# The second attention's constants computed in the first group's step and kept in DRAM, with later loads issued apart

## The chip, the cores and the metric

One core of a Trainium2 chip. The metric is the device time of one execution in microseconds (us), the median of three runs. Times of single instructions come from one execution that was taken with the hardware profiler.

## What is computed

Two layers over x (4 batches of 1024 rows, 256 wide; the kernel sees 4096 rows): an attention to a context of 77 keys a batch and a mixture of 8 experts with two chosen per row beside a shared feed-forward; then an attention to the same context with 16 equal heads, and a gated feed-forward.

```python
x = x + tanh(g_xattn[0]) * _L0_xattn_ref(layernorm(x), ctx, ctx, mask)
x = x + tanh(g_ffn[0])   * _L0_ffn_ref(layernorm(x), ...)     # experts, top 2 of 8, and a shared part
x = x + tanh(g_xattn[1]) * _L1_xattn_ref(layernorm(x), ctx, ctx, Wq, bq, Wk, bk, Wv, bv, Wo, bo)
x = x + tanh(g_ffn[1])   * _L1_ffn_ref(layernorm(x), w_gate, w_up, w_down)

def _L1_xattn_ref(Q, K, V, ...):
    q, k, v = Q @ Wq + bq, K @ Wk + bk, V @ Wv + bv
    attn = softmax(q @ k.T / sqrt(16), axis=1)                # over the queries
    return tile(attn @ v, 16) @ Wo + bo
```

`K` and `V` of the second attention depend on the context alone. So the kernel folds them with the weights into constants: `kqT` (keys times Wq, 128 x 616 numbers), `kbias` (77 x 4) and `vo` (values times Wo, and in row 96 the bias `bo`: 97 rows of 1024 numbers, 4 KB each).

## The kernel before

**Stages.** The 4096 rows are 8 groups of 512 (`NG`, four tiles of 128 rows each). First, for each group g, `step(g, ...)` runs the first attention of group g between the shared feed-forward and the routing of group g - 1; rows are scattered to DRAM by expert (`scatter`, from GpSimd). Then 71 expert tiles (`step2`), each loaded by `load_tile`, computed, biased by GpSimd (`add_bias`) and stored by `store_tile`. Then three rounds of the shared feed-forward for the halves of groups that were left out before (`late_up`, `late_down`, on inputs `lnT` that were kept in DRAM as `late_rows`), between which the second attention of batch 0 begins: GpSimd gathers the expert rows (`gather`, eight indirect DMAs a group), VectorE adds them (`x2`) and takes statistics (`stats3`), GpSimd makes the inverse deviation (`rstd3`), VectorE the shift (`shift3`), ScalarE normalizes (`norm3`), TensorE transposes (`t3`). Last, the four batches of the second attention and the gated feed-forward.

**Order.** All engines run instruction lists written out by hand and meet in semaphores; each engine works strictly in its own order. All plain DMAs are issued by SyncE (SP) in one order, a wait on SP holds all that follow; indirect DMAs come from GpSimd (POOL).

**Around the change, early.** SP's list opens with the first x, the context, three pieces of the shared weights (`wsh` into `stage`), the context by rows, six small loads, and `load_x(1, 1)`. VectorE's list opens with the statistics of group 0 and of group 1 (`ln1_stats(1, 1, 0)`, which waits for that second x), then the masks, `low_part` of the weights, and `row_max(0)`, on which ScalarE's `softmax(0)` waits. In group 0's step TensorE has no feed-forward yet and fills three places with short dummy matmuls (`keep_warm`, 5, 3 and 6 of them). Further down SP's list, after `step(1, 1)`, which ends in `store_mid(0, ...)` (the 512 KB of `x_shared`), comes a store of 1 MB of zeros to spare rows, then `step(2, ...)`: `store_late(1)` (two stores of 256 KB) and `load_expert(2)` (three loads of 256 KB into `stage`). ScalarE copies the first of these in `expert_high(2, 0)`, ahead of `logit_copy`, for which TensorE's `gate_back` waits.

**Around the change, late.** After the loop over expert tiles SP waits for the last expert matmul, issues six loads of weights of the second attention (`wk`, `wv`, `wqT`, `wo`, `bqk`, `bvr`), the last tile's store, four loads of `bo`, then `xa` (1 MB of `x_shared`) and `late_rows` by turns. The weights lie in SBUF where the expert stage's tiles were. TensorE computes `keys`, `queries` and `outs` between pieces of the first late round; ScalarE copies the results (`keys_copy`, `setup_copy`). `late_up(1, 0)` waits for `late_out(0, 0)` on VectorE, which stands behind `x2(0)` (gathers of group 0 and `xa`).

Of the kernel before, what the change touches and what calls it, by code (L numbers as in the profile page):

```python
# [6 lines left out]
B, S, D, KV = 4, 1024, 256, 77  # L7
NE, F = 8, 256
SF, LF = 512, 768
DH, NH = 16, 16  # L10
P = 128
# [26 lines left out]
def flamingo_kernel(nc, i, out):  # L38
    ctx = ExitStack()
    with ctx:  # L40
# [145 lines left out]
        wk = c1.put("wk", [P, KD, DH], F32)  # L186
        wv = c1.put("wv", [P, KD, P], F32)
        wqT = c1.put("wqT", [DH, D], F32)
        wo = c1.put("wo", [P, KD, D], F32)
        bqk = c1.put("bqk", [DH, 2], F32)  # L190
        bvr = c1.put("bvr", [P, 1], F32)
        kT = c1.put("kT", [DH, B, KV], F32)
        vT = c1.put("vT", [P, B, KV], F32)
        kqT = c1.put("kqT", [P, KD, B, KV], F32)
        kbias = c1.put("kbias", [KV, B], F32)
        vo = c1.put("vo", [97, B, D], F32)
        shift_sum = [cb.put(f"shift_sum{p}", [P, NG * 2 * GT], F32) for p in range(2)]
# [45 lines left out]

        late_rows = nc.dram_tensor("late_rows", [NL, 2, P, KD * GT * P], F32, kind="Internal").ap()
# [44 lines left out]
        def _(sp):  # L289
# [46 lines left out]
            small(bs2f, i["bs2"].partition_broadcast(3))  # L336
            load_x(1, 1)
# [16 lines left out]
            sp.wait_ge(sem("filled"), 1)  # L354
            small(xs[SPARE:ROWS, :].rearrange("(a p) d -> p a d", p=P),
# [50 lines left out]

            sp.wait_ge(sem("y_mm_done"), NT)
            for dst, src in ((wk.rearrange("p k j -> p (k j)"), "wk"),
                             (wv.rearrange("p k j -> p (k j)"), "wv"), (wqT, "wqT"), (wo.rearrange("p k j -> p (k j)"), "wo"),
                             (bqk, "bqk"), (bvr, "bv")):  # L410
                small(dst, i[src], "l1_in")
# [17 lines left out]
            load_late(1)  # L429
            load_a(1)  # L430
            load_late(2)
# [13 lines left out]
        def _(pool):  # L445
# [58 lines left out]
            rstd_of(0, 0, "n1_done")  # L504
            rstd_of(0, 1, "n1_done")
# [54 lines left out]
            pool.wait_ge(sem("y_mm_done"), NT)  # L560
            pool.wait_ge(sem("y_sum_done"), NT)
            pool.memset(vo[64:96, :, :], 0.0).then_inc(sem("filled"), 1)
# [74 lines left out]
        def _(act):  # L637
# [98 lines left out]

            def step(g, p, ffn=True, nxt=True):
# [47 lines left out]
            softmax(0)  # L785
            step(0, 0, ffn=False)
# [128 lines left out]
            def keys_copy():  # L915
                act.wait_ge(sem("setup_mm"), 1)
                act.activation(kT.rearrange("j b s -> j (b s)"), bank[0:DH, 4, 0:B * KV], ACT.Identity, bias=bqk[:, 1:2])\
                    .then_inc(sem("setup_copied"), 1)
                act.activation(vT.rearrange("j b s -> j (b s)"), bank[:, 5, 0:B * KV], ACT.Identity, bias=bvr)\
                    .then_inc(sem("setup_copied"), 1)  # L920

            def setup_copy():
                act.wait_ge(sem("setup_mm"), 2)
                for m in range(KD):
                    copy(kqT[:, m, :, :].rearrange("p b s -> p (b s)"), bank[:, 6 + m, 0:B * KV])\
                        .then_inc(sem("setup_copied"), 1)
                copy(kbias, bank[0:KV, 6, 400:400 + B]).then_inc(sem("setup_copied"), 1)
                act.wait_ge(sem("setup_mm"), 3)
                act.wait_ge(sem("filled"), 3)
                for h in range(2):  # L930
                    copy(vo[0:KV, 2 * h:2 * h + 2, :].rearrange("p b d -> p (b d)"), bank[0:KV, 5 - h, :])\
                        .then_inc(sem("setup_copied"), 1)

# [6 lines left out]
            keys_copy()  # L940
            late_silu(0, 3)
            late_high(0, 3)
            setup_copy()
# [59 lines left out]
        def _(pe):  # L1003
# [149 lines left out]

            def step(g, b, bn, p, ffn=True, nxt=True):

                f = g - 1
                if ffn:
                    up(f, 0)
                probs_t(g)
                if ffn:  # L1160
                    up(f, 1)
                else:
                    keep_warm(3)
                values(g, b)
                if ffn:
                    gate(f)
# [28 lines left out]
            keep_warm(5)  # L1195
# [4 lines left out]
            pe.wait_ge(sem("bias_ready"), 2)  # L1200
            for g in range(1, NG):
                step(g, g // GB, min(g + 1, NG - 1) // GB, g % 2, nxt=(g + 1 < NG))
# [15 lines left out]
            def tables():  # L1218
                pe.wait_ge(sem("ge_done"), 2)
                pe.wait_ge(sem("filled"), 2)  # L1220
                mm(bank[0:1, 7, 0:NT], ones8, ge_in, start=True, stop=True)
                mm(bank[0:1, 7, 128:128 + NT], shift8, ge_in, start=True, stop=True).then_inc(sem("count_mm"), 1)
# [112 lines left out]
            def keys():  # L1335
                pe.wait_ge(sem("l1_in"), 16 * 10)
                pe.wait_ge(sem("xTl_done"), NT)
                for k in range(KD):
                    mm(bank[0:DH, 4, 0:B * KV], wk[:, k, :], ctxT[:, :, k, :], start=(k == 0), stop=(k == KD - 1))
                for k in range(KD):  # L1340
                    last = mm(bank[:, 5, 0:B * KV], wv[:, k, :], ctxT[:, :, k, :], start=(k == 0), stop=(k == KD - 1))
                last.then_inc(sem("setup_mm"), 1)

            def queries():
                pe.wait_ge(sem("setup_copied"), 2)
                pe.wait_ge(sem("y_done"), NT)
                for m in range(KD):
                    mm(bank[:, 6 + m, 0:B * KV], wqT[:, m * P:(m + 1) * P], kT.rearrange("j b s -> j (b s)"), start=True, stop=True)
                for b in range(B):
                    last = mm(bank[0:KV, 6, 400 + b:401 + b], kT[:, b, :], bqk[:, 0:1], start=True, stop=True)  # L1350
                last.then_inc(sem("setup_mm"), 1)

            def outs():
                for b in range(B):
                    o = bank[0:KV, 5 - b // 2, (b % 2) * D:(b % 2 + 1) * D]
                    for k in range(KD):
                        last = mm(o, vT[:, b, :], wo[:, k, :], start=(k == 0), stop=(k == KD - 1))
                last.then_inc(sem("setup_mm"), 1)

# [89 lines left out]
            pe.wait_ge(sem("setup_copied"), 7)  # L1449
            t3(0)  # L1450
            late_down(1, 0, 2)
            late_down(1, 2, MS)
            t3(1)

            late_up(2, 0)
            scores3(0)
# [44 lines left out]
        def _(dve):  # L1501
# [447 lines left out]
            dve.wait_ge(sem("setup_copied"), 7)  # L1949
# [136 lines left out]
```

## Time and profile before

| | us |
|---|---|
| median of 3 runs (lowest to highest) | 679.34 (676.56 to 681.25) |
| the profiled execution, its own time | 679.27 |
| its span, first to last instruction | 677.5 |
| TensorE (PE) busy | 617.0 (91%) |
| VectorE (DVE) busy | 424.7 (63%) |
| ScalarE (ACT) busy | 377.4 (56%) |
| GpSimd (POOL) busy | 295.2 (44%) |
| mean granted TensorE clock | 0.971 of full speed |
| read from HBM, written | 43.68 MB, 31.33 MB |

A busy share is a mean over stages with different limits. What an edit is worth is read where it is made: in a timeline row, the number in brackets at the end is the time that the engine stood still ahead of the instruction, and what it waited for. SPq is SP's queue of DMA issues; its time is that of the issue, not of the transfer. In windows, the DMA share is the mean busy share of the core's 16 DMA engines.

### The profile page before, as it was taken

What the parts mean: (1) busy time and instruction counts of PE and PEld (TensorE: products, weight loads), DVE (VectorE), ACT (ScalarE), POOL (GpSimd) and SP (SyncE); (2) the same over time, 40 slices, a digit from 0 to 9 for tenths busy, and PEclk for the clock granted to TensorE, in tenths of its full rate; (3) what the DMA queues carried; (4) which work ended last, traced back from release to release, by engine and by line L of the source; (5) the groups of instructions that cost most, each with busy time, mean ns of one, the idle gap of its engine ahead of it and who ended that gap; (6) DMA issues with size and microseconds to landing.
All of it is one profiled execution on the core that took longest, in us unless ns stands there. A gap on an engine that the chain in (4) does not pass through costs nothing.

```text
span 677.5 us, 12755 instructions
## 1 busy us (share of the span) xinstructions
PE 617.0 (91%) x3602; PEld 507.3 (75%) x3602; DVE 424.7 (63%) x1255; ACT 377.4 (56%) x836; POOL 295.2 (44%) x376
## 2 busy tenths in 40 slices
PE   6689799898998999999999999997898988989986
PEld 5477677776776888888888877776676866867875
DVE  3668578785675666666666643759538838836432
ACT  3668788786634555555555542554644644555532
POOL 3225365665361444223323347744465574225033
PEclk8979899898999999999999999999998999999899
DMA  5335455544076933333333249120130421000000
GB/s 147 125 109 167 146 170 187 202 170 142 17 279 206 294 109 102 105 109 103 107 105 103 79 141 350 58 77 12 52 94 0 133 77 41 32 0 32 32 31 32
DMA packets 57775, 75.85 MB, mean 112 GB/s; under 512 B 7201, under 2 KB 47340, under 8 KB 57452
## 3 DMA queue, kind: packets, MB, share of 16 engines
q1 hardware_dynamic: 50364, 55.89, 25.7%
q0 software_dynamic: 7344, 19.14, 8.7%
q8 instruction: 33, 0.54, 0.3%
q14 instruction: 34, 0.28, 0.1%
HBM read 43.68 MB, written 31.33 MB: 111 GB/s over the span
## 4 chain that ended last, share of the span: by engine, by line
PE 52%; DVE 14%; issue 9%; ACT 9%; POOL 7%; DMA 5%; SPq 3%; POOLq 0%; ACTq 0%; DVEq 0%
PE bank L1069 11%; PE bank L1071 10%; PE bank L1070 10%; DVE sl L1881 3%; PE bank L1432 3%; PE bank L1433 3%; PE bank L1252 2%; PE bank L1243 2%; POOL yr L571 2%; ACT sl L890 2%; DVE xa L1804 2%; PE bank L1412 2%; PE bank L1375 2%; PE bank L1413 2%; DVE st L1813 1%
## 5 line engine op out<-in xcount | busy, mean ns | idle before, releaser
L527 POOL TENSOR_TENSOR yg<-yg,b 128x256 f32<-128x256 f32 x71 | 52.3, 737 | 115.5 <-ACT yg L639 115.5
L1412 PE MATMUL bank<-n4Th,wint 128*128 128x512 f32 x192 | 80.2, 418 | 10.6 <-DVE sl L1881 5.7
L1765 DVE TENSOR_TENSOR hb<-bank,b 128x512 f32<-128x512 f32 x71 | 49.1, 692 | 59.4 <-PE bank L1071 59.0
L490 POOL DMA_INDIRECT rows_by_expert<-n,pos x64 | 64.5, 1007 | 48.8 <-DVE pos L1649 32.4
L1413 PE MATMUL bank<-n4Tl,wint 128*128 128x512 f32 x192 | 78.0, 406 | 0.0
L589 POOL TENSOR_TENSOR g3l<-sl,g3h 128x512 fp32r<-128x512 f32 x36 | 46.5, 1293 | 64.1 <-ACT g3h L639 64.1
L571 POOL DMA_INDIRECT yr<-expert_out,out_row x64 | 63.5, 993 | 22.2 <-issue 18.1
L639 ACT ACTIVATE hTh<-bank 128x256 fp32r<-128x256 f32 x71 | 27.3, 384 | 82.0 <-PE bank L1252 82.0
L639 ACT ACTIVATE g3h<-sl 128x512 fp32r<-128x512 f32 x60 | 37.8, 630 | 41.9 <-DVE sl L1881 31.0
L1432 PE MATMUL bank<-wint,g3h 128*128 128x256 f32 x192 | 49.4, 297 | 10.7 <-DVE sl L1881 10.7
L1881 DVE TENSOR_TENSOR sl<-bank,sl 128x512 f32<-128x512 f32 x48 | 32.8, 684 | 38.3 <-ACT sl L890 38.0
L1069 PE MATMUL bank<-w13h,xTh 128*128 x142 | 56.4, 397 | 0.2 <-DVE xTl L1772 0.2
L1069 PE MATMUL bank<-n2Th,wsh 128*128 128x256 f32 (+1 forms) x128 | 44.9, 351 | 12.2 <-DVE x L1590 10.0
L1071 PE MATMUL bank<-w13h,xTl 128*128 x142 | 55.9, 394 | 0.0
L1070 PE MATMUL bank<-w13l,xTh 128*128 x142 | 55.7, 393 | 0.0
L1412 PEld LDWEIGHTS bank<-n4Th,wint 128*128 128x128 f32 x192 | 37.0, 193 | 23.1 <-DVE sl L1881 9.0
L1432 PEld LDWEIGHTS bank<-wint,g3h 128*128 128x128 f32 x192 | 37.3, 194 | 13.9 <-DVE sl L1881 13.1
L1433 PE MATMUL bank<-wint,g3l 128*128 128x256 f32 x192 | 47.3, 286 | 0.0
L1069 PE MATMUL bank<-w2h,hTh 128*128 x142 | 45.8, 323 | 0.3 <-DVE hTl L1769 0.3
L890 ACT ACTIVATE sl<-bank 128x512 f32<-128x512 f32 x48 | 28.3, 590 | 27.5 <-PE bank L1413 25.3
L1413 PEld LDWEIGHTS bank<-n4Tl,wint 128*128 128x128 f32 x192 | 37.2, 194 | 8.1
L1070 PE MATMUL bank<-n2Tl,wsh 128*128 128x256 f32 (+1 forms) x128 | 42.4, 331 | 0.0
(259 smaller groups left out, 1806.3 us busy)
## 6 DMA issues: line engine op xcount, KB each, us to landing
xg<-rows_by_expert SPq DMA_DIRECT2D x71, 128.0 KB, 2.1
expert_out<-yg SPq DMA_DIRECT2D x71, 128.0 KB, 1.7
stage<-in_wexp SPq DMA_DIRECT2D x24, 256.0 KB, 3.8
xin<-in_x SPq DMA_DIRECT2D x8, 512.0 KB, 4.6
x_shared<-x SPq DMA_DIRECT2D x8, 512.0 KB, 3.1
xa<-x_shared SPq DMA_DIRECT2D x4, 1024.0 KB, 11.1
out<-ost SPq DMA_DIRECT2D x8, 512.0 KB, 2.9
wint<-in_wint POOLq DMA_DIRECT2D x3, 768.0 KB, 10.3
```

What stands on the lines that cost most here:

```text
L490: pool.indirect_dma_start(out=xs, out_offset=bass.IndirectOffsetOnAxis(ap=pos[p][:, k, j:j + 1], axis=0), in_=n2[p][:, j, :], in_offset=No ...
L527: pool.tensor_tensor(yg[s], yg[s], b2[:, bass.ds(e, 1), :].rearrange("p a d -> p (a d)"), ALU.add)\
L571: pool.indirect_dma_start(out=yr[:, c, k, j, :], out_offset=None, in_=ys, in_offset=bass.IndirectOffsetOnAxis(ap=out_row[:, b * GB + c, k, ...
L639: return act.activation(dst, src, ACT.Copy)
L1069: mm(o, ah, bh, start=first, stop=False)
L1070: mm(o, ah, bl, start=False, stop=False)
L1071: return mm(o, al, bh, start=False, stop=final)
L1412: mm(o, s, n4Th[c][:, k, :], start=(k == 0), stop=False)
L1413: last = mm(o, s, n4Tl[c][:, k, :], start=False, stop=(k == KD - 1))
L1432: mm(bank[:, j, 0:D], g3h[:, k, t], wdv[:, k, :], start=(k == 0), stop=False)
L1433: last = mm(bank[:, j, 0:D], g3l[:, k, t], wdv[:, k, :], start=False, stop=(k == ML - 1))
L1881: tt(sl3[m % 2], bank[:, 2 * (m % 2) + 1, :], sl3[m % 2], ALU.mult).then_inc(sem("g3_done"), 1)
```

## The change

The weights of the second attention are loaded at the start, ahead of the second x. `keys`, `queries` and `outs` run in group 0's step in place of the dummy matmuls, with their copies on ScalarE, into tiles (`ck`) that lie where the weights of experts 4 to 7 come later. After group 1's step SP loads `bo` into row 96 of `vo0`, waits for it, and stores the three results to DRAM (`kq_kept`, `kb_kept`, `vo_kept`); ahead of expert 4's weights ScalarE waits for these stores. Behind the expert tiles the last tile's store is issued first; then three loads bring the constants back, and `load_a(1)` and `load_late(2)` wait for the gathers. The waits of the scores on the constants become waits on these loads (`l1_back`).

```diff
+        ck = Area(area_a + 4 * KD * 2 * F * 4, area_a + NE * KD * 2 * F * 4)
...
+        kq0 = ck.put("kq0", [P, KD, B, KV], F32)
+        kb0 = ck.put("kb0", [KV, B], F32)
+        vo0 = ck.put("vo0", [97, B, D], F32)
...
+        kq_kept = nc.dram_tensor("kq_kept", [P, KD * B * KV], F32, kind="Internal").ap()
+        kb_kept = nc.dram_tensor("kb_kept", [KV, B], F32, kind="Internal").ap()
+        vo_kept = nc.dram_tensor("vo_kept", [97, B * D], F32, kind="Internal").ap()
...
             small(bs2f, i["bs2"].partition_broadcast(3))
+            for dst, src in ((wk.rearrange("p k j -> p (k j)"), "wk"),
+                             (wv.rearrange("p k j -> p (k j)"), "wv"), (wqT, "wqT"), (wo.rearrange("p k j -> p (k j)"), "wo"),
+                             (bqk, "bqk"), (bvr, "bv")):
+                small(dst, i[src], "l1_in")
             load_x(1, 1)
...
             step(1, 1)
 
             sp.wait_ge(sem("filled"), 1)
+            small(vo0[96:97, :, :], i["bo"].unsqueeze(1).broadcast_to([1, B, D]), "bo_in")
+            sp.wait_ge(sem("setup_copied"), 7)
+            sp.wait_ge(sem("bo_in"), 16)
+            small(kq_kept, kq0.rearrange("p k b s -> p (k b s)"), "l1_out")
+            small(kb_kept, kb0, "l1_out")
+            small(vo_kept, vo0.rearrange("p b d -> p (b d)"), "l1_out")
+            sp.wait_ge(sem("filled"), 2)
             small(xs[SPARE:ROWS, :].rearrange("(a p) d -> p a d", p=P),
                   zeros.unsqueeze(1).broadcast_to([P, NE, D]), "spare_out")
...
+            store_tile(NT - 1, (NT - 1) % 4)
             sp.wait_ge(sem("y_mm_done"), NT)
-            for dst, src in ((wk.rearrange("p k j -> p (k j)"), "wk"),
...
-            store_tile(NT - 1, (NT - 1) % 4)
-            sp.wait_ge(sem("filled"), 3)
-            for b in range(B):
-                small(vo[96:97, b, :], i["bo"], "l1_in")
+            sp.wait_ge(sem("l1_out"), 48)
+            small(kqT.rearrange("p k b s -> p (k b s)"), kq_kept, "l1_back")
+            small(kbias, kb_kept, "l1_back")
+            small(vo.rearrange("p b d -> p (b d)"), vo_kept, "l1_back")
...
             load_a(0)
             load_late(1)
+            sp.wait_ge(sem("gathered0"), 128)
             load_a(1)
+            sp.wait_ge(sem("gathered1"), 128)
             load_late(2)
...
             rstd_of(0, 0, "n1_done")
+            pool.wait_ge(sem("shift0"), 1)
+            pool.memset(vo0[64:96, :, :], 0.0).then_inc(sem("filled"), 1)
+            pool.wait_ge(sem("filled"), 1)
...
-            pool.memset(vo[64:96, :, :], 0.0).then_inc(sem("filled"), 1)
...
+                if not ffn:
+                    queries_copy()
+                if g == 4:
+                    act.wait_ge(sem("setup_copied"), 7)
+                    act.wait_ge(sem("l1_out"), 48)
                 expert_high(g, 0)
...
+                else:
+                    outs_copy()
                 expert_high(g, 1)
...
             softmax(0)
+            keys_copy()
             step(0, 0, ffn=False)
...
-            keys_copy()
             late_silu(0, 3)
             late_high(0, 3)
-            setup_copy()
...
                 else:
-                    keep_warm(3)
+                    queries()
                 values(g, b)
...
                 else:
-                    keep_warm(6)
+                    outs()
...
             scores_back(0)
-            keep_warm(5)
+            keys()
...
             late_up(0, 2)
-            keys()
             late_up(0, 3)
             late_down(0, 0, 2)
-            queries()
-            outs()
             late_down(0, 2, MS)
...
             late_up(2, 0)
+            pe.wait_ge(sem("l1_back"), 48)
             scores3(0)
...
-            dve.wait_ge(sem("setup_copied"), 7)
+            dve.wait_ge(sem("l1_back"), 48)
             score_max(0)
```

`keys`, `queries`, `outs`, `keys_copy`, and the copies of `queries_copy` and `outs_copy` are the functions of before, on other PSUM banks.

## Rows read from the trace of the kernel before

**Rows 1.** The page's part 4: the chain that ended last, by engine

```profile
PE 52%; DVE 14%; issue 9%; ACT 9%; POOL 7%; DMA 5%; SPq 3%; POOLq 0%; ACTq 0%; DVEq 0%
```

**Rows 2.** Timeline, TensorE, late: start us, us, line, operation, out<-in, count, idle before

```profile
404.35 1.22 PE L1339 MATMUL bank<-ctxT,wk 128*16 128x308 f32 x4
...
406.42 0.63 PE L1069 MATMUL bank<-lnT0h,wsh 128*128 128x512 f32 x1
...
414.02 1.30 PE L1348 MATMUL bank<-kT,wqT 16*128 16x308 f32 x4
...
415.74 3.68 PE L1357 MATMUL bank<-wo,vT 128*77 128x256 f32 x16
...
419.06 0.47 PE L1069 MATMUL bank<-wsh,g3h 128*128 128x256 f32 x1
```

**Rows 3.** Timeline, late: VectorE (DVE) and TensorE at the first gathers

```profile
418.87 3.26 DVE L1804 SCALAR_TENSOR_TENSOR xa<-yr,gate_all,xa 128x256 f32<-128x256 f32 x8 [6.36 <-DMA yr<-expert_out,out_row]
...
427.47 0.15 DVE L1829 SCALAR_TENSOR_TENSOR nb<-mv,rs 128x4 f32<-128x4 f32 x1
...
423.06 0.47 PE L1069 MATMUL bank<-n4Th,wsh 128*128 128x512 f32 x1 [0.79 <-DVE xa L1920]
```

**Rows 4.** Timeline, late: SyncE's queue and GpSimd (POOL)

```profile
396.55 0.43 SPq L291 DMA_DIRECT2D wk<-in_wk  x1
...
399.39 0.43 SPq L381 DMA_DIRECT2D expert_out<-yg  x1
...
396.68 0.73 POOL L527 TENSOR_TENSOR yg<-yg,b 128x256 f32<-128x256 f32 x1 [0.52 <-ACT yg L639]
...
402.45 1.09 POOL L571 DMA_INDIRECT yr<-expert_out,out_row  x1 [3.98 <-DMA expert_out<-yg]
...
425.35 1.04 POOL L584 TENSOR_TENSOR rs<-ve,halfpow 128x4 f32<-128x4 f32 x1
```

**Rows 5.** Timeline, start: SyncE's queue and VectorE at the second load of x

```profile
7.25 0.38 SPq L297 DMA_DIRECT2D xin<-in_x  x1
...
13.82 1.41 DVE L1515 BATCH_NORM_STATS2 st<-xin 128x6 f32<-128x256 f32 x4 [7.40 <-DMA xin<-in_x]
...
21.07 0.47 DVE L1550 TENSOR_REDUCE negmax<-bank 128x4 f32<-128x308 f32 x1
```

**Rows 6.** Windows: stretch, us; PE, PEld, DVE, ACT, POOL busy; granted clock, DMA share, GB/s

```profile
12.00:13.00 1.00, 0.00 (x0) 0.00 (x0) 0.00 (x0) 0.97 (x2) 0.00 (x0) 1.00 0.07 16
...
64.00:66.00 2.00, 2.00 (x11) 1.09 (x10) 2.00 (x6) 1.90 (x5) 1.39 (x3) 1.00 1.04 343
...
72.00:74.00 2.00, 2.00 (x11) 2.00 (x10) 2.00 (x12) 1.64 (x4) 0.00 (x0) 0.50 0.31 115
...
406.00:408.00 2.00, 2.00 (x10) 1.56 (x9) 0.69 (x1) 1.50 (x3) 1.39 (x3) 1.00 1.03 403
```

**Rows 7.** Timeline: TensorE and ScalarE in group 0, ScalarE's copies late

```profile
24.57 1.99 PE L1055 MATMUL bank<-ctxr,probsT 77*128 77x256 f32 x8
...
31.27 1.50 PE L1010 MATMUL bank<-ident 128*128 128x128 f32 x12
...
35.66 1.08 ACT L639 ACTIVATE n2Th<-bank 128x512 fp32r<-128x512 f32 x2 [0.93 <-PE bank L1064]
...
406.85 0.51 ACT L917 ACTIVATE kT<-bank,bqk 16x308 f32<-16x308 f32 x1 [0.26 <-PE bank L1341]
...
419.45 1.08 ACT L639 ACTIVATE vo<-bank 77x512 f32<-77x512 f32 x2 [2.81 <-PE bank L1357]
```

**Rows 8.** Timeline in group 1's and 2's turn: store of x_shared, ScalarE, TensorE

```profile
59.34 0.38 SPq L309 DMA_DIRECT2D x_shared<-x  x1
...
69.43 0.63 ACT L639 ACTIVATE w13h<-stage 128x512 fp32r<-128x512 f32 x1 [3.53 <-DMA stage<-in_wexp]
...
70.59 0.41 PE L1139 MATMUL bank<-ident,logitT 8*128 8x8 f32 x4 [3.20 <-ACT logitT L639]
```

**Rows 9.** Tile x_shared, 40 to 260 us: its DMA's time to landing

```profile
DMA to landing us min/median/max: 3.0/3.1/6.9
```

More of the change, by code:

```diff
@@ L185, in flamingo_kernel @@
         c1 = Area(area_c, area_e)
[L186 to L193, printed above, removed]
         kqT = c1.put("kqT", [P, KD, B, KV], F32)
@@ L196, in flamingo_kernel @@
         vo = c1.put("vo", [97, B, D], F32)
+        ck = Area(area_a + 4 * KD * 2 * F * 4, area_a + NE * KD * 2 * F * 4)
+        wk = ck.put("wk", [P, KD, DH], F32)
+        wv = ck.put("wv", [P, KD, P], F32)
+        wqT = ck.put("wqT", [DH, D], F32)
+        wo = ck.put("wo", [P, KD, D], F32)
+        bqk = ck.put("bqk", [DH, 2], F32)
+        bvr = ck.put("bvr", [P, 1], F32)
+        kT = ck.put("kT", [DH, B, KV], F32)
+        vT = ck.put("vT", [P, B, KV], F32)
+        kq0 = ck.put("kq0", [P, KD, B, KV], F32)
+        kb0 = ck.put("kb0", [KV, B], F32)
+        vo0 = ck.put("vo0", [97, B, D], F32)
         shift_sum = [cb.put(f"shift_sum{p}", [P, NG * 2 * GT], F32) for p in range(2)]
@@ L559, in _ @@
                     keep_rows()
-            pool.wait_ge(sem("y_mm_done"), NT)
             pool.wait_ge(sem("y_sum_done"), NT)
-            pool.memset(vo[64:96, :, :], 0.0).then_inc(sem("filled"), 1)
             def gather(b, c, tiles):
@@ L735, in route_exp, with keys_copy, queries_copy, outs_copy @@
                 act.activation(elog, dlog, ACT.Exp).then_inc(sem("elog_done"), 1)
+            def keys_copy():
+                act.wait_ge(sem("setup_mm"), 1)
+                act.activation(kT.rearrange("j b s -> j (b s)"), bank[0:DH, 2, 0:B * KV], ACT.Identity, bias=bqk[:, 1:2])\
+                    .then_inc(sem("setup_copied"), 1)
+                act.activation(vT.rearrange("j b s -> j (b s)"), bank[:, 3, 0:B * KV], ACT.Identity, bias=bvr)\
+                    .then_inc(sem("setup_copied"), 1)
+            def queries_copy():
+                act.wait_ge(sem("setup_mm"), 2)
+                for m in range(KD):
+                    copy(kq0[:, m, :, :].rearrange("p b s -> p (b s)"), bank[:, m, 0:B * KV])\
+                        .then_inc(sem("setup_copied"), 1)
+                copy(kb0, bank[0:KV, 0, 400:400 + B]).then_inc(sem("setup_copied"), 1)
+            def outs_copy():
+                act.wait_ge(sem("setup_mm"), 3)
+                act.wait_ge(sem("filled"), 1)
+                for h in range(2):
+                    copy(vo0[0:KV, 2 * h:2 * h + 2, :].rearrange("p b d -> p (b d)"), bank[0:KV, 3 - h, :])\
+                        .then_inc(sem("setup_copied"), 1)
             def step(g, p, ffn=True, nxt=True):
@@ L913, in late_high @@
                 copy(lhh[:, m, :], lsil[m % 2]).then_inc(sem("hh_done"), 1)
[L915 to L932, printed above, removed]
             late_silu(0, 0)
@@ L1152, in rank, with keys, queries, outs @@
                 mm(o, onesb, rank_base.unsqueeze(1).broadcast_to([P, GT, NE]), start=False, stop=True).then_inc(sem("rank_done"), 1)
+            def keys():
+                pe.wait_ge(sem("l1_in"), 16 * 6)
+                for k in range(KD):
+                    mm(bank[0:DH, 2, 0:B * KV], wk[:, k, :], ctxT[:, :, k, :], start=(k == 0), stop=(k == KD - 1))
+                for k in range(KD):
+                    last = mm(bank[:, 3, 0:B * KV], wv[:, k, :], ctxT[:, :, k, :], start=(k == 0), stop=(k == KD - 1))
+                last.then_inc(sem("setup_mm"), 1)
+            def queries():
+                pe.wait_ge(sem("setup_copied"), 2)
+                for m in range(KD):
+                    mm(bank[:, m, 0:B * KV], wqT[:, m * P:(m + 1) * P], kT.rearrange("j b s -> j (b s)"), start=True, stop=True)
+                for b in range(B):
+                    last = mm(bank[0:KV, 0, 400 + b:401 + b], kT[:, b, :], bqk[:, 0:1], start=True, stop=True)
+                last.then_inc(sem("setup_mm"), 1)
+            def outs():
+                for b in range(B):
+                    o = bank[0:KV, 3 - b // 2, (b % 2) * D:(b % 2 + 1) * D]
+                    for k in range(KD):
+                        last = mm(o, vT[:, b, :], wo[:, k, :], start=(k == 0), stop=(k == KD - 1))
+                last.then_inc(sem("setup_mm"), 1)
             def step(g, b, bn, p, ffn=True, nxt=True):
@@ L1200, in _ @@
             pe.wait_ge(sem("bias_ready"), 2)
+            pe.wait_ge(sem("setup_copied"), 7)
             for g in range(1, NG):
@@ L1219, in tables @@
                 pe.wait_ge(sem("ge_done"), 2)
-                pe.wait_ge(sem("filled"), 2)
+                pe.wait_ge(sem("filled"), 3)
                 mm(bank[0:1, 7, 0:NT], ones8, ge_in, start=True, stop=True)
@@ L1333, in late_down @@
                 down(NG + v, lo, hi, lhh, lhl, range(GT))
[L1335 to L1358, printed above, removed]
             def t3(u):
@@ L1448, in _ @@
                 late_up(1, m)
-            pe.wait_ge(sem("setup_copied"), 7)
+            pe.wait_ge(sem("xTl_done"), NT)
             t3(0)
@@ L1452, in _ @@
             late_down(1, 2, MS)
+            pe.wait_ge(sem("y_done"), NT)
             t3(1)
             late_up(2, 0)
+            pe.wait_ge(sem("l1_back"), 48)
             scores3(0)
```

3 lines of the change are left out of this document (removed).

## The prediction

> **What bounds the kernel now.** I read the profiled execution in this order: the page's chain that ended last, the timeline of each engine in the two stretches that the change edits (0 to 70 us and 395 to 430 us), then the DMA share and the granted clock in short windows. The chain lies on TensorE for 52% of the span, and on DMA for only 5% [rows 1]. So a transfer costs time only where an engine stands still for it, and the question is which waits of the two stretches grow or shrink.
>
> The late stretch holds the work that leaves. TensorE runs `keys` from 404.35 to 406.42 and `queries` with `outs` from 414.02 to 419.06 [rows 2]: 2.07 + 5.04 = 7.1 us in the middle of matmuls without a gap. It then stands still 0.79 us before the second late group, at 423.06, for `late_out(0, 0)`, which stands behind `x2(0)`, which waits until 418.87 for the first eight gathers [rows 3]. Those gathers start at 402.45, after the last store of an expert tile has landed, and that store went out at 399.39, behind six weight loads, though its data were ready at 396.68 + 0.73 = 397.41 [rows 4]. In the early stretch nothing is spare: from the layer norm of group 0 to the first matmul of group 1 each step waits for the one before.
>
> **The first 40 us: +4.0 us (2 to 7).** Six loads now stand ahead of `load_x(1, 1)` on SP's queue. In their old place they took SP from 396.55 to 399.39, 2.8 us [rows 4]; their 0.43 MB at 343 GB/s [rows 6] are 1.3 us, and many of their rows are tiny. VectorE waits 7.40 us for that load of x, until 13.82, and then works in a row up to the score maxima at 21.07 [rows 5]; the softmax of group 0 waits for these. Between 0.8 and 2.8 us late I take 1.5, since the queue still had a backlog when the load was issued at 7.25. `keys` on TensorE fits into this delay. `queries` must wait for ScalarE's two copies, some 0.5 us each [rows 7], which now stand between softmax and `pt_copy`; then it runs 1.72 us (414.02 to 415.74, [rows 2]) ahead of `values`, which began at 24.57 [rows 7]: together +1.4 us. `outs` takes the place of the warm-up matmuls at 31.27; it ends 3.68 us later at the length of [rows 2], its copies take 1.08, the next weight copy 0.63 [rows 7, 8], so the copy of the transposed `n2` starts at 31.27 + 3.68 + 1.08 + 0.63 = 36.7 instead of 35.66 [rows 7]: +1.0. The sum is 3.9; at the half clock the matmuls would cost 3 us more, and a clock that stays full behind `outs` would give some 2 back. POOL's early memset and the added waits for copies long done cost nothing: POOL and TensorE stand still there anyway.
>
> **The stores to DRAM in group 1's turn: +18 us (16 to 21.5).** This is the largest term. The SP queue gets one small load, a wait for its landing, and three stores, ahead of the 1 MB of zeros, two late stores and the weights of expert 2. The wait itself holds all of these: the store of `x_shared` goes out at 59.34 [rows 8] and lands 3.1 us later by its median [rows 9], and the small load behind it no earlier, so SP goes on at about 62.5 instead of 59.8. Then come 1.35 us for three more issues (0.45 each, as the six loads of [rows 4]). The cover that is gone: ScalarE already waits 3.53 us for expert 2's first weights, until 69.43, with TensorE behind it [rows 8]. Anything that is late here adds in full.
>
> How long the store of `vo` takes is not in the trace. It is 97 rows of 4 KB, 0.397 MB. Spread evenly over 16 engines at 343 GB/s [rows 6] it takes 1.2 us; on one engine it takes sixteen times as long: 403 GB/s at a DMA share of 1.03 is 24.5 GB/s an engine, 16 us, and 343 at 1.04 is 20.6, 19 us [rows 6]. I take the one-engine end, 17 us. 97 is prime, so its rows have no equal shares on more than one engine up to 16, while the kernel's other large stores have 128 rows. The nearest row is the second load of x: from 12 to 13 us the DMA share is 0.07, about one engine of sixteen [rows 6], while VectorE still waits for that load [rows 5]. A transfer lands with its last engine, and one engine can be far behind the rest.
>
> The Trainium skill ("DMA: Bandwidth & Descriptors", section "Why a DMA increments its semaphore by 16 and not by 1") says that a transfer runs on the largest number of engines up to 16 that divides the outermost counts of both sides, and names 127 partitions as a case of one engine. By that rule the sum is the one below, 709; by an even spread it would be 684. No row here shows a transfer of 97 rows.
>
> On that engine, at 22 GB/s: `vo` starts to move at about 64.5 and ends at 81.5; its sixteenth of the zeros (66 KB, 3.0 us), of two late stores (33 KB, 1.5) and of the first weight load (16 KB, 0.75) follow, and with 0.7 to land it is 87.5, against 69.43 [rows 8]: +18. With the two rates above for `vo` and a start up to 1 us off it is 16 to 21.5. Fifteen engines stand idle meanwhile.
>
> **Behind the expert tiles: +8 us (4 to 11).** Three things help. 7.1 us of matmuls are gone; the last store goes out 1.9 us earlier; the later loads wait for the gathers. But `vo` comes back as 97 rows, issued third at about 398.9, ahead of `xa` and `late_rows`. On its engine it moves from 400.3 for 17 us, and about a dozen gathers share that engine (8 KB each, 0.37 us, say 4 us in all): 421.3. `xa`'s sixteenth, 66 KB, takes 3.0 and 0.7 to land: 425.0. `late_rows` lands at about 428. From the start of `x2(0)` to the second late group it was 423.06 - 418.87 = 4.2 us [rows 3], so that group starts at 429.2: +6.1. TensorE has stood still some 14 us by then. After a shorter stop at 70 us the granted clock was 0.50 from 72 to 74 [rows 6], the lower level of 1.2 GHz, and about 4 us of matmuls at half speed lose 2 us. With 16 us and little sharing the group is 4 late and the clock may hold, with 19 us and more sharing it is 9 late and the clock falls: 4 to 11. What is late next is all that follows, since TensorE, ScalarE and VectorE wait on each other from here on. The wait for the constants that come back costs nothing: `scores3(0)` wants them 20 us later.
>
> **Sum.** 4 + 18 + 8 = 30 us on the profiled execution's own 679.27 (span 677.5 and 1.77 around it), which is the median, 679.34, within 0.1: **709**.
>
> **Rivals.**
> *Even spread.* If the 97 rows spread over the engines, SP's wait and 0.71 MB more at 343 GB/s remain: between 2.1 and 6.2 us, say 3.6. Behind the expert tiles the gain is then POOL's to set: sixteen gathers, two memsets and `rstd3` run from 402.45 to 425.35 + 1.04 = 426.4 [rows 4], 2.0 earlier now, so VectorE's shift comes at 424.4 instead of 427.47 [rows 3]: 3.1, less 0.6 for a clock that may fall in the wait. 4 + 3.6 - 2.5 = +5.1: 684. For it: every transfer seen so far looks even for most of its time. Against it: the prime count.
> *Faster.* One mechanism, at 415 us: TensorE takes up the second late group as soon as its own 7.1 us and the 0.79 us wait are gone, because the gathers land early in an emptier queue, and the additions hide in the early idle time but for the 1.5 us of x. 679.3 - 7.9 + 1.5 = 673. It decides only if expert 2's weights come within the old wait and POOL's chain gives way; the first needs an even spread and more, and [rows 4] speak against the second.
>
> **Chances.** One engine 0.83, even spread 0.13, faster 0.03, anything else 0.01. The bounds of the forecast's terms give 679.3 + 22 = 701 and 679.3 + 39.5 = 719; I widen these to 694 and 721, for an engine that shares more or less with the gathers, which holds about 8 in 10. About 1% is what a measurement of this kernel can tell from no change. Slower by over 1% (686) is nearly all of the first case and a little of the second, 0.87; within 1% 0.11; faster by over 1% 0.02.
>
> **What would show it.** Right: in the changed profile ScalarE waits some 20 us for `stage` about 25 us after the first late store, with a DMA share near 0.06 meanwhile; a second such stretch of low DMA share stands behind the last expert tile, and `x2(0)` waits for `xa` rather than for the gathers. The step from 0 to 58 us is about 4 us longer. Wrong: DMA shares near 1 in both places, and a wait for `stage` of 6 to 8 us; then the spread holds. If SP's queue lets the weight loads pass the store, the largest term is gone.

## The result, and the profile after

| | before | after |
|---|---|---|
| median, us (10 runs each, beside one another) | 679.75 | 717.88 |
| lowest to highest | 676.56 to 682.85 | 712.54 to 720.22 |
| span of the profiled execution, us | 677.5 | 716.5 |
| mean granted clock | 0.971 | 0.941 |

The changed kernel takes 1.0554 of the time (95% interval 1.0516 to 1.0591): 38 us more. Laid beside each other, the two traces are apart by 6.3 us at the store of `x_shared` for group 0, by 24.5 at the first copy of expert 2's weights, by 26.4 at the last expert tile and by 39.0 at the end. That is 6.3 in the first stretch (forecast 4), 18.2 in group 1's turn (forecast 18), 1.9 over the groups and expert tiles between, and 12.6 behind the expert tiles (forecast 8).

The page's part 4, first line: TensorE's share of the chain has grown by 3 points from [rows 1], that of DMA from 5 to 7%, SPq's from 3 to 4%.

```profile
PE 55%; DVE 13%; ACT 8%; issue 7%; DMA 7%; POOL 5%; SPq 4%; ACTq 0%; POOLq 0%; DVEq 0%
```

**The first stretch.** Timeline of TensorE: start and length in us, line, operation, out<-in, count, idle before.

```profile
24.15 1.80 PE L1191 MATMUL bank<-kT,wqT 16*128 16x308 f32 x4
25.75 1.12 PE L1193 MATMUL bank<-bqk,kT 16*77 16x1 f32 x8
26.79 3.78 PE L1081 MATMUL bank<-ctxr,probsT 77*128 77x256 f32 x8
...
34.26 3.69 PE L1057 MATMUL bank<-n1T,ctxT 128*77 128x512 f32 x4 [0.69 <-ACT n1T L657]
37.75 3.97 PE L1200 MATMUL bank<-wo,vT 128*77 128x256 f32 x16
```

The queries stand ahead of the values, which begin 2.2 us later than in [rows 7] and take 3.78 us instead of 1.99: the granted clock is 0.50 from 25 to 38 us. `outs` takes 3.97 where the dummies took 1.50 [rows 7]; only its first 0.7 us lie at the half clock. The second x arrived only 0.4 us late, at 14.18 for 13.82 [rows 5].

**Group 1's turn.** SP's queue; here the length is that of the issue, not of the transfer. Then ScalarE's first copy of expert 2's weights, and last, from the kernel before, the issue of the loads of these weights.

```profile
65.64 0.38 SPq L316 DMA_DIRECT2D x_shared<-x  x1
66.06 0.75 SPq L298 DMA_DIRECT2D vo<-in_bo  x1
68.90 0.34 SPq L298 DMA_DIRECT2D kq_kept<-kq  x1
69.28 0.44 SPq L298 DMA_DIRECT2D kb_kept<-kb  x1
69.76 0.26 SPq L298 DMA_DIRECT2D vo_kept<-vo  x1
70.07 4.96 SPq L298 DMA_DIRECT2D rows_by_expert<-zeros  x1
75.07 10.87 SPq L324 DMA_DIRECT2D late_rows<-n2Th  x1
85.98 0.88 SPq L324 DMA_DIRECT2D late_rows<-n2Tl  x1
86.91 2.37 SPq L311 DMA_DIRECT2D stage<-in_wexp  x3
...
93.96 0.63 ACT L657 ACTIVATE w13h<-stage 128x512 fp32r<-128x512 f32 x1 [21.76 <-DMA stage<-in_wexp]
...
63.16 3.21 SPq L304 DMA_DIRECT2D stage<-in_wexp  x3
```

Windows of the same stretch: busy time of PE, PEld, DVE, ACT, POOL, granted clock, DMA share, GB/s.

```profile
78.00:80.00 2.00, 0.00 (x0) 0.00 (x0) 0.00 (x0) 0.00 (x0) 0.00 (x0) 0.50 0.60 208
80.00:82.00 2.00, 0.00 (x0) 0.00 (x0) 0.00 (x0) 0.00 (x0) 0.00 (x0) 0.50 0.06 23
82.00:84.00 2.00, 0.00 (x0) 0.00 (x0) 0.00 (x0) 0.00 (x0) 0.00 (x0) 0.50 0.06 27
84.00:86.00 2.00, 0.00 (x0) 0.00 (x0) 0.00 (x0) 0.00 (x0) 0.00 (x0) 0.50 0.06 27
```

`vo_kept` leaves at 69.76. From 80 to 86 us one DMA engine of sixteen moves data (a share of 0.06), no compute engine works, and SP itself stands in the issue of the late store: 10.87 us for an instruction that otherwise takes about one. The weights leave 21.3 us behind the store of `x_shared`, where they left 3.8 behind it before. ScalarE's wait of 3.53 us [rows 8] has become 21.76.

**Behind the expert tiles.** The same views of the late stretch.

```profile
425.20 0.22 SPq L298 DMA_DIRECT2D vo<-vo_kept  x1
425.47 3.51 SPq L436 DMA_DIRECT2D xa<-x_shared  x1
429.02 5.67 SPq L328 DMA_DIRECT2D n4Th<-late_rows  x1
434.73 12.38 SPq L328 DMA_DIRECT2D n4Tl<-late_rows  x1
...
426.50 1.09 POOL L589 DMA_INDIRECT yr<-expert_out,out_row  x1 [2.65 <-DMA expert_out<-yg]
...
453.71 3.26 DVE L1828 SCALAR_TENSOR_TENSOR xa<-yr,gate_all,xa 128x256 f32<-128x256 f32 x8 [17.16 <-DMA xa<-x_shared]
...
457.90 0.77 PE L1095 MATMUL bank<-n4Th,wsh 128*128 128x512 f32 x1 [16.90 <-DVE xa L1944]
...
442.00:444.00 2.00, 0.00 (x0) 0.00 (x0) 0.00 (x0) 0.00 (x0) 1.39 (x3) 1.00 0.41 125
448.00:450.00 2.00, 0.00 (x0) 0.00 (x0) 0.00 (x0) 0.00 (x0) 1.30 (x2) 0.50 0.86 308
```

The last store leaves sooner and the first gather waits 2.65 us instead of 3.98 [rows 4]; but `vo` comes back as 97 rows ahead of `xa`, and `x2(0)` waits for `xa` and no longer for the gathers, as in [rows 3]. TensorE stands still 16.90 us, for 0.79 in [rows 3]. The DMA share does not fall to 0.06 here: while GpSimd issues gathers it is 0.38 to 0.54 from 438 to 448. With the load split, the run `e2_load_96` below, the gathers alone make 0.34 (434 to 436 us), which leaves about one engine's 0.06 of the 0.41 here, an estimate; the cause is shown by the time of that run.

### The profile page after: what moved, and what is told of

It is laid out like the page before. It is cut to its first block, busy times and chain, and to the rows that moved or that the text cites. A ratio compares the mean times of both kernels' runs of the same rounds, so it can differ in the third digit from the quotient of the medians.

```text
span 716.5 us, 12704 instructions
## 1 busy us (share of the span) xinstructions
PE 619.7 (86%) x3574; PEld 508.7 (71%) x3574; DVE 424.7 (59%) x1255; ACT 376.9 (53%) x836; POOL 295.7 (41%) x376
## 4 chain that ended last, share of the span: by engine, by line
PE 55%; DVE 13%; ACT 8%; issue 7%; DMA 7%; POOL 5%; SPq 4%; ACTq 0%; POOLq 0%; DVEq 0%
PE bank L1095 11%; PE bank L1097 10%; PE bank L1096 10%; DMA xa<-x_shared 4%; DVE sl L1905 3%; PE bank L1457 3%; PE bank L1458 2%; PE bank L1302 2%; PE bank L1293 2%; ACT sl L937 2%; SPq L298 2%; PE bank L1437 2%; SPq L324 2%; PE bank L1438 2%; DVE xa L1828 2%
```

## The experiments

The theory: a transfer of 97 rows runs on one DMA engine, and what stands behind it on that engine is late. The rivals: the volume (0.71 MB more written), the place of the stores on SP's queue, the spreading of the late loads, and, for the first stretch, the half clock.

**97 rows as 96 and 1, one way and both ways.**

```diff
-            small(vo_kept, vo0.rearrange("p b d -> p (b d)"), "l1_out")
+            small(vo_kept[0:96, :], vo0[0:96, :, :].rearrange("p b d -> p (b d)"), "l1_out")
+            small(vo_kept[96:97, :], vo0[96:97, :, :].rearrange("p b d -> p (b d)"), "l1_out")
...
-            small(vo.rearrange("p b d -> p (b d)"), vo_kept, "l1_back")
+            small(vo[0:96, :, :].rearrange("p b d -> p (b d)"), vo_kept[0:96, :], "l1_back")
+            small(vo[96:97, :, :].rearrange("p b d -> p (b d)"), vo_kept[96:97, :], "l1_back")
```

The store alone (the waits for `l1_out` count 64 instead of 48):

> One part alone: the store of vo0 to vo_kept goes as one transfer of 96 rows and one of 1 row; the load back keeps its 97 rows. Theory (the 97 rows go through a single DMA engine, and the transfers behind them wait there): ScalarE's wait for expert 2's stage falls from 21.76 us to 8 or less, the SP rows of 4.96 and 10.87 us fall below 1 us, the 2 us windows from 80 us on no longer show a DMA share of 0.06, and the end comes 14 to 17 us earlier than in the changed kernel, near 702 us (ratio to the kernel before 1.030 to 1.036). Rival, the volume: 0.71 MB more has to be written whatever its rows, so nothing moves by more than 2 us, 716 us (1.05). Rival, the place: SP stands too long ahead of the loads of weights (waits for bo and for the copies), the stall falls to 15 us at best, 711 us (1.046).

The load alone:

> One part alone: the load of vo back goes as 96 rows and 1 row; the store keeps its 97 rows. Theory (one DMA engine carries the 97 rows): the SP rows of 5.67 and 12.38 us behind the expert tiles fall below 1 us, VectorE's wait for xa before the first x2 falls from 17.16 us to 4 or less, term C falls from 12.6 to between 0 and 3, and the end comes 9 to 13 us earlier than in the changed kernel, 705 to 709 us (1.037 to 1.043). Rival, the spreading itself (load_a and load_late behind waits for the gathers) makes the late lead: the first x2 comes no more than 2 us earlier, 716 us (1.05).

Both:

> Both transfers of vo split into 96 rows and 1 row. Theory: the two savings add, 24 to 30 us, so 688 to 694 us; against the kernel before 1.011 to 1.021, which leaves term A (6.3 us) and the rest of terms B and C (2 to 8 us). Rival, the volume or the spreading: 714 us or more (1.05).

Against the kernel before: 1.0338 (1.0271 to 1.0405) for the store, 1.0355 (1.0278 to 1.0432) for the load, 1.0151 (1.008 to 1.0222) for both; medians 704.27, 705.14 and 689.73. From the changed kernel's 1.0554 these are 2.16, 1.99 and 4.03 points of 680 us: 14.7, 13.5 and 27.4. The first two make 28.2, so they add, as far as intervals of some 5 us on either side can tell. The wait for `stage` with the store split, a window of that stretch, then the first `x2` with the load split:

```profile
81.26 0.63 ACT L658 ACTIVATE w13h<-stage 128x512 fp32r<-128x512 f32 x1 [8.81 <-DMA stage<-in_wexp]
...
80.00:82.00 2.00, 0.00 (x0) 0.00 (x0) 0.00 (x0) 0.74 (x2) 0.00 (x0) 0.50 1.05 391
```

```profile
436.21 3.26 DVE L1829 SCALAR_TENSOR_TENSOR xa<-yr,gate_all,xa 128x256 f32<-128x256 f32 x8 [2.64 <-DMA yr<-expert_out,out_row]
```

Same bytes, same place; the wait for `stage` falls by 13 us (a little less than was expected), all engines move data (a share of 1.05 where 0.06 stood), and `x2(0)` waits for its gathers again. The volume is out as the main cause. A wait of 8.81 us, not 3.53, stays.

**The cost by itself.** In the kernel before, SP stores n rows of 4 KB behind `load_x` in its steps 2 to 5.

```diff
                 if load:
                     load_x(g + 2, p)
+                if g in probe_at:          # {2: 97, 3: 96, 4: 77, 5: 100}
+                    n = probe_at[g]
+                    small(probe[n], w13h[0:n, 0:2, :].rearrange("p a n -> p (a n)").bitcast(F32), f"probe_out{n}")
```

> The disputed cost by itself: in the kernel before, SP stores n rows of 4 KB to DRAM behind load_x in its steps 2, 3, 4 and 5, with n = 97, 96, 77 and 100. Theory (the transfer is spread over the largest number of engines up to 16 that divides its rows: 1, 16, 11 and 10): 97 rows land 16 to 18 us after issue, 96 in 2.5 to 4, 77 in 3 to 4, 100 in 3.5 to 5; after the 97 rows the next store and loads of weights are late, after the others not. Rival, the bytes count (388, 384, 308 and 400 KB): 97, 96 and 100 land within 1 us of one another.

Windows after the 97 rows (issued at 66.35), the 96 (92.45), the 77 (111.13) and the 100 (134.12):

```profile
72.00:74.00 2.00, 2.00 (x11) 2.00 (x11) 1.21 (x5) 1.24 (x4) 0.00 (x0) 0.50 0.08 32
...
76.00:78.00 2.00, 2.00 (x15) 1.26 (x14) 1.15 (x8) 1.32 (x3) 0.20 (x1) 1.00 0.06 27
96.00:98.00 2.00, 2.00 (x10) 0.99 (x9) 1.87 (x8) 2.00 (x5) 0.00 (x0) 1.00 0.14 51
...
116.00:117.00 1.00, 1.00 (x7) 0.34 (x6) 0.34 (x2) 0.00 (x0) 0.06 (x1) 1.00 0.43 164
138.00:139.00 1.00, 1.00 (x5) 0.45 (x4) 1.00 (x6) 0.06 (x1) 0.00 (x0) 1.00 0.54 213
```

The 97 rows show one engine at 27 GB/s, at 76 to 78 still, ten microseconds after the issue; at that rate 0.397 MB would take 14.7 us, an estimate. The 96 rows, one fewer, landed 4.7 us after their issue, with 512 KB of x ahead of them; 2.5 to 4 was expected. How many engines the 77 and the 100 rows ran on can't be read here, since x's load is in the same windows; both were through some 6 us after the issue. The landing of the 97 is not in the trace. A result that was not asked for: in this place the 97 rows harmed little. From one store of `x_shared` to the next, 58.27 to 82.76, it is 24.49 us, where the trace of before has 23.56 (59.34 to 82.90). The four probes together made one execution of 686.89 us, beside a median of 681.51. So it looks as if the price were not the transfer's length but what waits behind it; the next runs test that.

**The place.** The small load of `bo`, its waits and the three stores go to SP's step 2, behind `load_x`, once with 97 rows and once split.

```diff
                 if load:
                     load_x(g + 2, p)
+                if g == 2:
+                    small(vo0[96:97, :, :], i["bo"].unsqueeze(1).broadcast_to([1, B, D]), "bo_in")
+                    sp.wait_ge(sem("setup_copied"), 7)
+                    sp.wait_ge(sem("bo_in"), 16)
...
```

> Place alone: both transfers of vo keep their 97 rows; the three stores (with bo and its waits) move from in front of the zeros to SP's step 2, behind the loads of expert 2's weights and of x for group 4. Theory (what costs is not the 97-row transfer but what waits behind it on its one engine): it ends before the next store of x_shared is due, as 97 rows did in the kernel with the four probes (next store 1 us late at most), so the wait for expert 2's stage falls from 21.8 to 3 to 5 us and the end comes 15 to 18 us earlier than in the changed kernel, 700 to 703 us (1.027 to 1.033). Rival, the slow transfer costs wherever it stands: expert 3's weights wait instead, the stall moves to group 3 and 712 to 718 us remain.

> Both: vo as 96 rows and 1 row each way, and the stores in SP's step 2 behind load_x. Theory: the 8.9 us wait for expert 2's stage that the split left falls to 3 to 5 us; 684 to 686 us (1.003 to 1.008), where the rest is term A, 3 to 6 us, less what the late stage gains. Rival, the 5 us left in the stall are the volume of the stores and not their place: 688 to 691 us, as with the split alone.

With 97 rows 707.84, 1.0408 (1.0364 to 1.0453): 10 us better than the changed kernel, not 15 to 18. ScalarE's copies there, and SP's row for the stores:

```profile
74.12 0.63 ACT L658 ACTIVATE w13h<-stage 128x512 fp32r<-128x512 f32 x1 [3.08 <-DMA stage<-in_wexp]
...
79.33 0.28 SPq L298 DMA_DIRECT2D vo_kept<-vo  x1
...
103.07 0.63 ACT L658 ACTIVATE w13h<-stage 128x512 fp32r<-128x512 f32 x1 [8.88 <-DMA stage<-in_wexp]
```

Expert 2's wait is back at 3.08 us, so the place did that; but `bo`'s load now lands behind x's, `vo_kept` leaves 7.6 us behind the load of x, where the probe stood right behind it, and expert 3's weights wait 8.88 us instead. Both answers hold a part. Split, 684.31, 1.0068 (1.0039 to 1.0097): 5.6 us under the split alone, though the two intervals touch, and the waits say the same: 3.36 us for expert 2 and no wait for expert 3, where the split alone had this:

```profile
78.04 0.63 ACT L659 ACTIVATE w13h<-stage 128x512 fp32r<-128x512 f32 x1 [8.87 <-DMA stage<-in_wexp]
```

So what the split had left of that stall was the place, not the volume.

**The late order.** On the split kernel, `load_a(1)` and `load_late(2)` without the waits for the gathers; then the last store behind the three loads; and, on the kernel before, the two edits alone.

```diff
-            sp.wait_ge(sem("gathered0"), 128)
             load_a(1)
-            sp.wait_ge(sem("gathered1"), 128)
             load_late(2)
```

> On the split kernel, one part undone: load_a(1) and load_late(2) no longer wait for the gathers. Theory (loads at once share the engines with the gathered rows): VectorE's wait for yr before the first x2 grows from 3.3 us to 4 to 7, and the end comes 0 to 3 us later than the split kernel, 690 to 693 us (1.015 to 1.02). Rival, the first rstd of the late stage waits for GpSimd's 16 gathers and two fills and not for transfers: the first nb stays within 0.5 us of where it stands from the last store, and the time stays the same.

```diff
-            store_tile(NT - 1, (NT - 1) % 4)
             sp.wait_ge(sem("y_mm_done"), NT)
...
             small(vo[96:97, :, :].rearrange("p b d -> p (b d)"), vo_kept[96:97, :], "l1_back")
+            store_tile(NT - 1, (NT - 1) % 4)
```

> On the split kernel, another part undone: the last tile's store is issued behind the loads of kqT, kbias and vo instead of ahead of them. Theory: the store leaves 1.5 to 2 us later and shares the engines with 0.7 MB of loads, GpSimd's wait before the first gather grows from 2.65 to 4 to 6 us, and since its queue of gathers binds the first rstd, the end comes 1.5 to 4 us later than in the split kernel, 691 to 694 us. Rival: the gathers are not on the path, and the time stays that of the split kernel.

> One part of the change alone, on the kernel before: the last tile's store ahead of the constants' loads, load_a(1) and load_late(2) behind the gathers; the constants are still made where they were. Theory (this part gains by itself; it is the store and the load back that lost): GpSimd's wait before the first gather falls from 3.98 to 2.7 us, the wait for yr before the first x2 from 6.36 to 3 to 4.5, the first nb comes 1.3 to 3 us earlier, and the end at 676.5 to 678.5 us (0.995 to 0.998). Rival: keys, queries and outs bind this stretch in the kernel before, and the time stays (0.998 to 1.002).

692.07 (1.0188, 1.0147 to 1.0228) without the spread, 693.60 (1.0197, 1.0157 to 1.0237) with the store last; the split kernel had 1.0151, and the intervals overlap, so the times lean the expected way and settle nothing. The rows show more. The first `x2` without the spread, and the first gather with the store last:

```profile
426.98 3.26 DVE L1828 SCALAR_TENSOR_TENSOR xa<-yr,gate_all,xa 128x256 f32<-128x256 f32 x8 [6.26 <-DMA yr<-expert_out,out_row]
```

```profile
414.04 1.09 POOL L590 DMA_INDIRECT yr<-expert_out,out_row  x1 [5.08 <-DMA expert_out<-yg]
```

In the split kernel these waits were 3.26 and 2.65 us. VectorE's first shift (`nb`), counted from the last expert tile, comes after 28.0 us in the split kernel and after 30.8 in both of these. Yet on the kernel before, where both edits shorten the same waits, the time stays: 679.93 beside 680.01, 1.0009 (0.9983 to 1.0035). The rival holds. There `x2(0)` starts 5.4 us earlier than in [rows 3], counted from the last expert tile (16.8 us behind it instead of 22.2), but VectorE then waits for TensorE, and the first shift comes only 1.0 us earlier:

```profile
399.59 1.09 POOL L573 DMA_INDIRECT yr<-expert_out,out_row  x1 [1.60 <-DMA expert_out<-yg]
...
413.03 3.25 DVE L1806 SCALAR_TENSOR_TENSOR xa<-yr,gate_all,xa 128x256 f32<-128x256 f32 x8 [1.01 <-DMA yr<-expert_out,out_row]
...
420.46 0.75 DVE L1922 SCALAR_TENSOR_TENSOR xa<-bank,gains,xa 128x512 f32<-128x512 f32 x1 [4.18 <-PE bank L1073]
```

**The first stretch.** Three kernels on the one with the split and the moved stores: 14 dummy products behind `keys()`; the queries behind the first values, and with them ScalarE's copy of the keys behind that of `probsT`; all products of the constants left out, with dummy products in their place and the copies reading other tiles.

```diff
             keys()
+            keep_warm(14)
```

> Term A's clock, on the kernel with the split and the moved stores: 14 products of the identity with itself behind keys() on TensorE, in the 2 to 3.6 us in which it waits for probs with nothing to do. Theory (the idle stretch that the change leaves there is what the half clock follows, and the first group's products then take twice as long: queries 2.42 for 1.3 us, values 3.78 for 1.99, t1 1.94 for 1.06, scores 3.4 for 1.94): the granted clock stays at 1.00 to some 36 us, the first store of x_shared comes 2 to 4 us earlier than 64.34, at 60 to 62, and the end at 680 to 682.5 us (1.001 to 1.004). Rival: the half clock falls somewhere in the first 45 us whatever is done there, as in the kernel before too, so the fill only moves it, and the end stays within 1 us of 684.

```diff
-                else:
-                    queries()
                 values(g, b)
+                if not ffn:
+                    queries()
```

> Term A's order, on the kernel with the split and the moved stores: the queries go behind the first values on TensorE instead of ahead of them, and the copy of the keys behind that of probsT on ScalarE. Theory (two insertions on the path from probs to x, 0.9 us of copies and 1.8 to 3.5 us of queries, of which the wait of 1.06 us for x takes some): the values begin at 24.5 to 25 instead of 27.6, the first x comes 2.5 to 3.5 us earlier, t1 for group 1 1 to 2.5 us earlier, and the end at 682 to 683.5 us (1.003 to 1.005). Rival: the half clock takes back what the order gives, 684.

```diff
             def queries():
-                pe.wait_ge(sem("setup_copied"), 2)
-                for m in range(KD):
-                    mm(bank[:, m, 0:B * KV], wqT[:, m * P:(m + 1) * P], kT.rearrange("j b s -> j (b s)"), start=True, stop=True)
+                keep_warm(2)
...
             def outs():
+                keep_warm(5)
...
```

> Term A's price, on the kernel with the split and the moved stores: all products of the constants on TensorE are left out of the first group's steps (3 and 6 products with the identity stand in their place, as in the kernel before, and one behind the first scores); loads, copies on ScalarE (from ctxT and ctxr instead of the products' banks), stores and the load back stay, so the second attention is computed from other numbers. Theory (what is left of the loss is TensorE's products on the path, queries 1.8 to 3.5 us and outs 3.6 to 4.9 less the 1.3 to 1.5 of the products they replaced): the end comes 3 to 5 us earlier than with them, 679.5 to 681.5 us (0.999 to 1.002). Rival: the six loads ahead of x for group 1 and the copies ahead of probsT make it, and 683 to 684.5 us stay (1.005 to 1.007).

685.33 (1.0071, 1.0042 to 1.0101) with the fill, 684.98 (1.0062, 1.003 to 1.0093) with the other order: both as without them; neither expectation held, and the rivals did. TensorE with the fill, then with the other order (one product makes two of the counted records, so 14 dummies are x28):

```profile
22.49 3.29 PE L1039 MATMUL bank<-ident 128*128 128x128 f32 x28
...
27.86 2.83 PE L1084 MATMUL bank<-ctxr,probsT 77*128 77x256 f32 x8
...
34.37 3.69 PE L1060 MATMUL bank<-n1T,ctxT 128*77 128x512 f32 x4 [0.69 <-ACT n1T L660]
```

```profile
24.41 3.78 PE L1085 MATMUL bank<-ctxr,probsT 77*128 77x256 f32 x8 [0.68 <-ACT probsT L660]
28.12 2.41 PE L1195 MATMUL bank<-kT,wqT 16*128 16x308 f32 x4
30.33 1.11 PE L1197 MATMUL bank<-bqk,kT 16*77 16x1 f32 x8
31.38 1.97 PE L1052 MATMUL bank<-ident,n 128*128 128x128 f32 x8
```

The fill kept the full clock through the queries, and the half clock then fell on the scores: the granted clock is 1.00 from 19 to 28 us and 0.50 from 29 to 39. In the other order the values begin at 24.41 instead of 27.64, but the queries stand in front of the next transposes instead. Without the products the time is 679.67 beside 679.77, 1.0000 (0.9973 to 1.0027). So the last 4.6 us were TensorE's products on the path. That the loads, copies and stores are free is not shown by this. The last kernel makes the products nowhere, so its late stretch is lighter than that of the kernel before, and the even time is a balance: in its profiled execution the store of `x_shared` goes out at 61.51, 3.1 us behind the mean of the three executions with the first group of before (58.40), and the first shift comes 28.4 us behind the last expert tile, 2.4 sooner than in the kernel before (30.8).

## Why the forecast came out

The forecast was 709 us, with 694 to 721 around it; 717.88 lies inside, 9 us above the number. By its steps, on the profiled executions:

**The stores, +18: measured 18.2.** The step that carried the sum held, with its mechanism: one engine, the zeros, late stores and weights behind it, nothing else moving. The Trainium skill ("DMA: Bandwidth & Descriptors", section "Why a DMA increments its semaphore by 16 and not by 1") has a transfer run on the largest number of engines up to 16 that divides the outermost counts of both sides. The share of 0.06 for 97 rows and 4.7 us to landing for 96 agree with it. One detail was missing: the forecast let SP issue on and the data queue at the engine, but SP itself stood 4.96 and 10.87 us in two issues. It seems to have made no difference to the sum: the zeros, issued at 70.07, landed 21.9 us later (5.9 in the kernel before), at 92.0, where the forecast's times, moved by the 6.3 us of the first stretch, give about 91.5. So that engine was still behind two microseconds before the weights were there, at 93.96. No run parts the hold of SP from the queue at the engine, and no row shows the forecast's 0.7 us to land by itself; an agreement within 0.2 us is closer than its terms were known.

**The first 40 us, +4: measured 6.3.** Mis-sized, inside its 2 to 7. The term "1.5 for the second x" was 0.4. "`outs` 1.0" was right: from its start to the copy of the transposed `n2` it is 43.25 - 37.75 = 5.5 us, where the dummies' row and that copy in [rows 7] are 4.4 apart. What was too small stands between these two. The values began 2.2 us later, of which x makes 0.4, so "queries and copies 1.4" was 1.8; and values and scores ran at the half clock (3.78 for 1.99 and 3.69 for 1.94), which the sum left out and put at 3 us more. The half clock does not belong to the change alone, though: in the two later executions with the first group of before it fell on values and scores too (3.62, and 3.39 to 3.60), and there `x_shared` went out at 57.60 and 58.27. How the 6.3 parts between products and clock stays open. Over the eight profiled executions with this first group (the changed kernel and seven of the experiments, with the products in the changed kernel's order and without the fill) the store of `x_shared` went out at 62.60 to 65.89, mean 64.53; in the three with the first group of before at 57.60, 58.27 and 59.34. That is 6.1 between the means. In medians of whole executions the products are worth 4.6.

**Behind the expert tiles, +8: measured 12.6.** Right mechanism, wrong size, above its bound of 11. The second late group starts 457.90 - 423.06 - 26.43 = 8.4 us later than the last tile (423.11 - 396.68 = 26.43 is the tile's own shift), where "+6.1" stood; `xa` came 28.5 us after the issue of `vo`, not 26.1. At the first shift the loss is 10.2 us, where 6.1 + 2 stood; the half clock, put at 2, is there in the windows. One sign did not come: a second stretch with a DMA share near 0.06. Gathers ran meanwhile, and the share was 0.41 at 442 us. That one engine holds `xa` up is shown by the split of the load alone, which took SP's 12.38 us down to 0.43 and the first `x2` back to its gathers. And 1.4 us belong to the execution of before: from the shift's row of batch 2 to the end it takes 677.5 - 514.62 = 162.88 us, the changed kernel 716.5 - 552.15 = 164.35, and the kernel before with the late order alone 678.1 - 513.80 = 164.30. These are the rows:

```profile
514.62 1.26 DVE L1829 SCALAR_TENSOR_TENSOR nb<-mv,rs 128x4 f32<-128x4 f32 x1 [0.91 <-POOL rs L584]
```

```profile
552.15 1.27 DVE L1853 SCALAR_TENSOR_TENSOR nb<-mv,rs 128x4 f32<-128x4 f32 x1 [0.91 <-POOL rs L602]
```

**Not in the forecast:** 1.9 us between expert 2's first copy and the last expert tile. The kernel before with the late order alone, which is the kernel before up to there, takes as long as the changed one (396.19 - 67.06 = 329.1 us, and 423.11 - 93.96 = 329.2, where the kernel before has 396.68 - 69.43 = 327.3). So two executions of the same code differ by as much.

**The rivals.** "Even spread", 684, has the number of the split and moved kernel (684.31), but that is chance, since in that kernel the stores stand elsewhere. What the rival describes is the split alone, with the stores in their old place: 689.73, some 10 us above the kernel before (5.4 to 15.1) where the rival had 5.1. Its 3.6 for wait and volume was too small: the wait for `stage` was 8.87 us, 5.3 more than in [rows 8]. "Faster" stays out: no kernel here beats the one before, and the one that only takes the late order equals it.

In ratios, taken one behind the other: 5.54 points, of which 4.03 are the 97 rows, 0.83 the place of the stores (1.0151 to 1.0068, with intervals that overlap) and 0.68 the products (1.0068 to 1.0000). Nothing is left over, but for the balance told above.

## What to carry to other kernels

Count the rows of every large transfer before its bytes: 97 rows, a prime count, left fifteen of sixteen engines idle here, and splitting off the one row cost one more issue. Then look at what stands behind a slow transfer on the same engine, as its own end may matter to nobody. And work moved to where an engine "only runs dummies" is not free when that stretch is a chain in which each engine waits for the one before; price it as if it were on the path.

## What the runs showed of the chip beside that

SP's issue instructions took 4.96, 10.87, 5.67 and 12.38 us behind the 97-row transfers, and 0.4 to 1.2 with 96 and 1 in the same places: the issuing engine itself is held up, and with it every transfer that would have gone to the idle engines. Executions of one kernel differ with the granted clock: over 27 runs of the kernel before, mean clocks of 0.958 to 0.977 go with 683.89 to 676.35 us, and a straight line through them falls by 3.7 us for each 0.01. In all fourteen profiled executions, of either kernel and with the fill too, a stretch at the half clock fell in the first 45 us: from 13 to 20 us and again from 37 to 44 in the kernel before, from 25 to 38 in the changed one.
